# An attention and mixture-of-experts layer: the projections' split of x moved a chunk ahead, and query places for all four units of two chunks

## The chip, the cores and the metric

The kernel runs on one core of one Trainium2 chip. The metric is the device time in microseconds (us) of one execution of the whole program. Three runs of the kernel before are shown, and one further execution was taken by the hardware profiler; the profile's rows are of that one.

## The reference

The input x is [4, 2048, 512], that is N = 8192 tokens of 512 channels. One layer is computed in float32:

```python
q = (x @ Wq.T).reshape(b, t, H, D).transpose(0, 2, 1, 3)   # H = 16 heads of D = 32
k, v = x @ Wk.T, x @ Wv.T                                  # one head, shared by all
q, k = apply_rope(q), apply_rope(k[:, None])
probs = softmax(where(causal, q @ k.T * D ** -0.5, -inf))
x = layernorm(x + (probs @ v).reshape(b, t, HID) @ Wo.T)
out = silu(x @ sw1) * (x @ sw3) @ sw2 + routed experts (top 2 of 8)
x = layernorm(x + out)
```

(The lines are shortened; the rotation's angle depends on the head alone, so the kernel folds it into the weights.)

## The kernel before

The program is a row of stages, each with its own block of instructions per engine, and the engines meet at the end of each block: `projections` (lines 114 to 308), `attention` (from line 311), then the output projection with the norm, routing and the experts. The change touches `projections` alone.

**Tiling.** The tokens are taken in NCH = 16 chunks of CH = 512. Products are made nearly exact by splitting each factor into a rounded part and a rest and adding three products. So x arrives transposed in `xt`; ScalarE writes its rounded part `xh` (`round_x`, line 292), VectorE the rest `xl` (`rest_of_x`, line 264), and TensorE multiplies `wh`*`xh`, `wl`*`xh` and `wh`*`xl` (line 220). Each of the three tiles has two places, r = c % 2. A chunk is five units of 12 matmuls, each into a PSUM bank of its own: unit 0 holds the keys (three copies) and the values, units 1 to 4 (`NG` = 4) hold four heads of queries each. Then four transposes turn the values (line 226).

**What leaves a chunk.** Of unit 0, VectorE copies the keys to `kst` (line 272) and the values to `vt` (line 273), subtracts the rounded keys (line 275), and takes the turned values into `vst` (line 285). Of each query unit g, ScalarE writes the rounded part `qhi` (line 302) and VectorE the rest `qlo` (line 279). SyncE stores them: two stores of 256 KB for each query unit (line 161), one of `kst` (line 164; it has SR + 1 = 97 rows of 2048 bytes) and one of `vst` (line 165). GpSimd loads x (line 177).

**What orders it.** Everything is by hand-written waits on semaphores.
- `s_mm` counts TensorE's finished units, six for a chunk with the transposes, `s_ev` the emptied ones. TensorE waits before a chunk for `xl` (line 215), before each unit for its bank (line 217), and before the transposes for `vt` (line 223).
- `qhi` and `qlo` have two places each, g % 2. So ScalarE, before unit g, waits until both stores from that place have landed (line 301): units 2 and 3 wait for the stores of units 0 and 1 of the same chunk, units 0 and 1 for those of units 2 and 3 of the chunk before.
- `kst` and `vst` have two places, by chunk. VectorE waits on line 270 until the stores of chunk c - 2 have landed.
- The split of the next chunk's x stands in the middle of a chunk: ScalarE rounds x of c + 1 after its unit 1 (line 304), VectorE takes the rest after its unit 2 (line 282).
- GpSimd loads x of chunk c + 2 once the rest of chunk c is taken (line 176). After x of chunk 15, GpSimd waits for the stores of the first four chunks (lines 201 to 203) and then issues the first ten loads of `attention`, from the stored queries, keys and values (lines 204 to 206).

```python
158  sp.wait_ge(s_ev, UN * c + UN + 2 + g)
215  pe.wait_ge(s_xl, c + 3)
217  pe.wait_ge(s_ev, UN * c + n + 1)
223  wait_alone(pe, s_vt, c + 1)
270  dve.wait_ge(s_kv[r], 32 * i + 32)
294  act.wait_ge(s_mm, UN * c + UN)
301  act.wait_ge(s_q[g % 2], 32 * (NG // 2) * c + 32 * (g // 2) + 32)
```

Of the kernel before, what the change touches and what calls it, by code (L numbers as in the profile page):

```python
# [5 lines left out]
def build(nc, B, T, HID, H, F, NE, TOPK,  # L6
# [16 lines left out]
    f32, f32r, bf16, i32 = mybir.dt.float32, mybir.dt.float32r, mybir.dt.bfloat16, mybir.dt.int32  # L23
    ALU, ACT, AX = mybir.AluOpType, mybir.ActivationFunctionType, mybir.AxisListType
    ds = bass.ds

    P, PLOG = 128, 7
# [4 lines left out]
    NG = H // HG  # L32
    CH = 512
    NCH = N // CH
# [32 lines left out]
    def sb(stack, name, shape, dt=f32):  # L67
        return stack.enter_context(nc.sbuf_tensor(name, shape, dt))

    def wait_alone(eng, s, value):  # L70


        eng.wait_ge(s, value)
        eng.sem_inc(s_passed, 1)

    s_passed = sem(top, "s_passed")
    psum = top.enter_context(nc.psum_tensor("psum", [P, 8, 512], f32))
# [36 lines left out]
    def projections():  # L114
        with ExitStack() as st:
# [11 lines left out]
            kst = sb(st, "kst", [SR + 1, 2, CH], f32r)  # L127
            vt = sb(st, "vt", [P, CH])
            vst = sb(st, "vst", [P, 2, CH // P, D])
            qhi = sb(st, "qhi", [P, 2, CH], f32r)  # L130
            qlo = sb(st, "qlo", [P, 2, CH], f32r)
            s_w, s_wkv, s_rot, s_step = sem(st, "s1_w"), sem(st, "s1_wkv"), sem(st, "s1_rot"), sem(st, "s1_step")
            s_x = [sem(st, f"s1_x{r}") for r in range(2)]
            s_xh, s_xl, s_mm, s_ev = sem(st, "s1_xh"), sem(st, "s1_xl"), sem(st, "s1_mm"), sem(st, "s1_ev")
# [2 lines left out]
            s_q = [sem(st, f"s1_q{r}") for r in range(2)]  # L137
# [6 lines left out]
            @block.sync  # L144
            def _(sp):
                sp.dma_start(wq[:, :, :, :, :].rearrange("p c h e d -> p c (h e d)"),
                             wq_t.rearrange("(c p) n -> p c n", p=P)).then_inc(s_w, 16)
                sp.dma_start(cos[:, :, :], rope_cos).then_inc(s_w, 16)
                sp.dma_start(sin[:, :, :], rope_sin).then_inc(s_w, 16)
                sp.dma_start(w[:, :, 0:P], wkv_t.rearrange("(c p) n -> p c n", p=P)).then_inc(s_wkv, 16)  # L150
                for r in range(2):
                    sp.sem_inc(s_kv[r], 32)
                    sp.sem_inc(s_q[r], 32)
                with sp.Fori(0, NCH // 2) as i:
                    for r in range(2):
                        c = 2 * i + r
                        for g in range(NG):
                            sp.wait_ge(s_ev, UN * c + UN + 2 + g)
                            for part, src in ((0, qhi), (1, qlo)):
                                dst = q_dram[part, g].rearrange("j d n -> (j d) n")  # L160
                                sp.dma_start(dst[:, ds(c * CH, CH)], src[:, g % 2, :].bitcast(f32)
                                             ).then_inc(s_q[g % 2], 16)
                        sp.wait_ge(s_ev, UN * c + UN + UN)
                        sp.dma_start(k_dram[:, ds(c * CH, CH)], kst[:, r, :].bitcast(f32)).then_inc(s_kv[r], 16)
                        sp.dma_start(v_dram[:, ds(c * (CH // P), CH // P), :],
                                     vst[:, r, :, :]).then_inc(s_kv[r], 16)
                for r in range(2):
                    sp.wait_ge(s_kv[r], 32 + 32 * (NCH // 2))
                    sp.wait_ge(s_q[r], 32 + 32 * NCH * (NG // 2))

            @block.gpsimd
            def _(pool):
                x_cols = x_t.rearrange("(c p) n -> p c n", p=P)

                def load(c, r):
                    wait_alone(pool, s_xl, c + 1)
                    pool.dma_start(xt[:, r, :, :], x_cols[:, :, ds(c * CH, CH)]).then_inc(s_x[r], 16)

                load(0, 0)
                load(1, 1)  # L180
                pool.memset(ident[:, :], 0.0).then_inc(s_init, 1)
                pool.memset(mask_q[:, :, :], 0.0).then_inc(s_init, 1)
                pool.memset(mask_k[:, :, :], 0.0).then_inc(s_init, 1)
                pool.memset(zero[:, :], 0).then_inc(s_init, 1)
                pool.wait_ge(s_init, 4)
                pool.affine_select(out=ident[:, :], in_=ident[:, :], compare_op=ALU.not_equal, fill=1.0,
                                   base=0, pattern=[[-1, P]], channel_multiplier=1).then_inc(s_init, 1)

                pool.affine_select(out=mask_q[:, :, :], in_=mask_q[:, :, :], compare_op=ALU.is_ge, fill=MASKED,
                                   base=0, pattern=[[0, HG], [-1, P]], channel_multiplier=1).then_inc(s_init, 1)  # L190
                pool.affine_select(out=mask_k[:, :, :], in_=mask_k[:, :, :], compare_op=ALU.is_ge, fill=MASKED,
                                   base=0, pattern=[[0, HG], [1, P]], channel_multiplier=-1).then_inc(s_init, 1)
                pool.wait_ge(s_init, 7)
                pool.tensor_copy(identb[:, :], ident[:, :]).then_inc(s_init, 1)

                pool.dma_start(list_dram.rearrange("(p t) e -> p (t e)", p=P), zero[:, :]).then_inc(s_list, 16)
                with pool.Fori(1, NCH // 2) as i:
                    for r in range(2):
                        load(2 * i + r, r)
                pool.wait_ge(s_list, 16)  # L200
                for r in range(2):
                    wait_alone(pool, s_kv[r], 32 + 32 * (T // CH // 2))
                    wait_alone(pool, s_q[r], 32 + 32 * (T // CH) * (NG // 2))
                load_rounded(pool, qm_first, s_qm_first, 0)
                load_keys(pool, ks_first, km_first, vs_first, s_k_first, 0)
                load_queries(pool, qs_first, s_q_first, 0)
# [32 lines left out]
            def _(dve):  # L239
# [24 lines left out]
                def rest_of_x(c, r):  # L264
                    dve.wait_ge(s_xh, c + 1)
                    nc.vector.tensor_tensor(xl[:, r, :, :], xt[:, r, :, :], xh[:, r, :, :].bitcast(f32), ALU.subtract  # L266
                                            ).then_inc(s_xl, 1)

                def chunk(c, i, r, prepare):
                    dve.wait_ge(s_kv[r], 32 * i + 32)  # L270
                    dve.wait_ge(s_mm, UN * c + MM0 + 1)
                    nc.vector.tensor_copy(kst[0:SR, r, :], psum[0:SR, 0, :]).then_inc(s_k, 1)
                    nc.vector.tensor_copy(vt[SR:P, :], psum[SR:P, 0, :]).then_inc(s_vt, 1)
                    dve.wait_ge(s_k, c + 2)
                    nc.vector.tensor_tensor(kst[2 * D:SR, r, :], psum[2 * D:SR, 0, :],
                                            kst[2 * D:SR, r, :].bitcast(f32), ALU.subtract).then_inc(s_ev, 1)
                    for g in range(NG):
                        dve.wait_ge(s_hi, NG * c + g + 1)
                        nc.vector.tensor_tensor(qlo[:, g % 2, :], psum[:, 1 + g, :],
                                                qhi[:, g % 2, :].bitcast(f32), ALU.subtract).then_inc(s_ev, 1)  # L280
                        if g == NG // 2 and prepare:
                            rest_of_x(c + 1, 1 - r)
                    dve.wait_ge(s_mm, UN * c + MM0 + UN)
                    v_turned = psum[:, NG + 1, 0:CH // P * D].rearrange("p (j d) -> p j d", d=D)
                    nc.vector.tensor_copy(vst[:, r, :, :], v_turned).then_inc(s_ev, 1)
# [4 lines left out]
            @block.scalar  # L290
            def _(act):
                def round_x(c, i, r):
                    act.wait_ge(s_x[r], 16 * i + 16)
                    act.wait_ge(s_mm, UN * c + UN)
                    nc.scalar.activation(xh[:, r, :, :], xt[:, r, :, :], ACT.Copy).then_inc(s_xh, 1)

                def chunk(c, i, r, prepare):
                    for g in range(NG):
                        act.wait_ge(s_mm, UN * c + MM0 + 2 + g)

                        act.wait_ge(s_q[g % 2], 32 * (NG // 2) * c + 32 * (g // 2) + 32)
                        nc.scalar.activation(qhi[:, g % 2, :], psum[:, 1 + g, :], ACT.Copy).then_inc(s_hi, 1)
                        if g == NG // 2 - 1 and prepare:
                            round_x(c + 1, i + r, 1 - r)

                act.sem_inc(s_mm, MM0)
                round_x(0, 0, 0)
                chunks(act, chunk)
# [1349 lines left out]
```

## Time and profile before

| what | us |
|---|---|
| median of 3 runs | 4787.49 (4785.18 to 4787.62) |
| the profiled execution | 4784.89 |
| its span, first to last instruction | 4783.1 |
| TensorE busy in the span | 4383.3 (92%) |
| VectorE, ScalarE, GpSimd busy | 2587.2, 1949.3, 1942.4 |

The execution is 1.8 us longer than its span. A busy TensorE counts a matmul that runs at the lower clock as busy for longer. In the rows, PE is TensorE, DVE VectorE, ACT ScalarE, POOL GpSimd and SP SyncE; L220 is line 220 of the kernel; a "q" behind an engine marks its issuing side. In square brackets at the end of a timeline row stands how long the engine had been idle before it, and whose work ended that.

### The profile page before, as it was taken

How to read it: one execution, taken by the hardware profiler on the slowest of the kernel's cores; microseconds unless marked ns; L12 is line 12 of the kernel's file. 1: busy time of each engine (PE TensorE's matmuls, PEld its weight loads, DVE VectorE, ACT ScalarE, POOL GpSimd, SP SyncE). 2: the span in 40 equal slices, each digit the busy share in tenths (PEclk: the TensorE clock that was granted, in tenths of full speed). 3: DMA queues.
4: the chain of work that ended last, by engine and by line, in shares of the span. 5: the costliest groups of instructions: out<-in, count | busy, mean ns of one | idle time of the engine just before them, and what ended most of it. 6: DMA issues, size and time to landing. Idle time of an engine off the chain costs nothing. (4 is left out here: it accounts for less than half of the span.)

```text
span 4783.1 us, 74380 instructions
## 1 busy us (share of the span) xinstructions
PE 4383.3 (92%) x25547; PEld 2627.2 (55%) x25637; DVE 2587.2 (54%) x4264; ACT 1949.3 (41%) x3508; POOL 1942.4 (41%) x1367
## 2 busy tenths in 40 slices
PE   6776889999999999999998995989999999998999
PEld 5652223333333333333333554868888888877888
DVE  4336777778786888788772554312222222212777
ACT  1113446666665666666663111112222222222554
POOL 0003456666676677666673002621111111111555
PEclk9887889999999999999999997999999999999999
DMA  4454212233132332232213445221113211134555
GB/s 163 165 168 109 78 46 69 75 101 90 57 89 76 98 86 76 64 99 71 62 55 98 167 165 192 61 100 58 61 57 110 105 58 61 57 137 170 179 183 171
DMA packets 237609, 488.31 MB, mean 102 GB/s; under 512 B 27901, under 2 KB 97406, under 8 KB 233934
## 3 DMA queue, kind: packets, MB, share of 16 engines
q1 hardware_dynamic: 187698, 323.44, 19.2%
q0 software_dynamic: 49696, 161.96, 13.0%
q8 instruction: 140, 2.29, 0.2%
q14 instruction: 75, 0.61, 0.0%
HBM read 303.60 MB, written 181.18 MB: 101 GB/s over the span
## 5 line engine op out<-in xcount | busy, mean ns | idle before, releaser
L707 DVE TENSOR_REDUCE mparts<-psum 128x1 f32<-128x512 f32 (+2 forms) x2176 | 1347.8, 681 | 476.7 <-PE psum L584 282.6
L464 POOL TENSOR_TENSOR both<-probs 128x1024 f32<-128x1024 f32 x512 | 1218.2, 2400 | 745.4 <-ACT probs L656 744.5
L656 ACT ACTIVATE probs<-psum 128x512 f32<-128x512 f32 x2176 | 1187.9, 595 | 791.3 <-PE psum L557 588.8
L557 PE MATMUL psum<-qs,ks 97*128 97x512 f32 x2176 | 875.8, 475 | 15.7 <-DMA qs<-mrow 8.8
L557 PEld LDWEIGHTS psum<-qs,ks 97*128 97x128 f32 x2176 | 353.1, 194 | 708.2 <-ACT probs L656 562.5
L921 PE MATMUL psum<-wbuf,e_xh 128*128 x2176 | 641.5, 376 | 42.6 <-issue 41.1
L600 PE MATMUL psum<-probs,vs 128*32 128x512 f32 x4352 | 602.7, 627 | 1.8 <-ACT o_t L671 1.6
L921 PEld LDWEIGHTS psum<-wbuf,e_xh 128*128 128x128 f32 x2176 | 406.0, 190 | 99.8 <-issue 60.1
L1000 DVE SCALAR_TENSOR_TENSOR e_h<-psum,rlist,e_g 128x448 f32<-128x448 f32 x136 | 93.0, 684 | 675.9 <-ACT e_g L962 675.9
L1540 POOL COPY idx<-rlist 128x1 int32 x136 | 24.8, 183 | 956.0 <-PE psum L912 952.1
L584 PE MATMUL psum<-km,qm 32*128 32x512 f32 (+2 forms) x2816 | 289.8, 439 | 126.1 <-DVE mparts L707 109.9
L921 PE MATMUL psum<-wbuf,e_xl 128*128 x1088 | 402.9, 370 | 0.0
L962 ACT ACTIVATE e_g<-psum,rlist 128x448 f32<-128x448 f32 x136 | 86.3, 635 | 666.1 <-PE psum L921 666.1
L936 PE MATMUL psum<-wbuf,e_hh 112*128 x1088 | 353.0, 406 | 1.5 <-DVE e_hl L1011 1.5
L612 PE MATMUL psum<-both,ones 128*32 128x256 f32 x4096 | 336.6, 401 | 1.3 <-POOL both L464 1.3
L1358 PE MATMUL psum<-wbuf,e_xh 128*128 128x448 f32 x1024 | 299.0, 374 | 2.8 <-DVE e_xl L1438 2.8
L584 PEld LDWEIGHTS psum<-km,qm 32*128 32x128 f32 x2816 | 127.1, 190 | 316.1 <-DVE mparts L707 231.8
L718 DVE RECIPROCAL rden<-rden 128x128 f32<-128x128 f32 x256 | 239.9, 940 | 59.7 <-ACT rden L677 59.7
L1011 DVE TENSOR_TENSOR e_hl<-psum,e_hh 112x512 fp32r<-112x512 f32 x136 | 94.0, 691 | 300.4 <-ACT e_hh L971 300.4
L798 PE MATMUL psum<-wo,at 128*128 128x512 f32 x512 | 232.8, 598 | 17.0 <-DMA xs<-in_x 15.8
L220 PE MATMUL psum<-xh,wh 128*128 128x512 f32 x320 | 140.5, 439 | 97.3 <-DVE xl L266 97.3
L921 PEld LDWEIGHTS psum<-wbuf,e_xl 128*128 128x128 f32 x1088 | 206.8, 190 | 16.7
(183 smaller groups left out, 5402.9 us busy)
## 6 DMA issues: line engine op xcount, KB each, us to landing
wbuf<-w_dram SPq DMA_DIRECT2D x20, 2816.0 KB, 13.1
qs<-q_dram POOLq DMA_DIRECT2D x96, 512.0 KB, 7.0
r_dram<-y SPq DMA_DIRECT2D x136, 256.0 KB, 2.0
raw<-in_w_all SPq DMA_DIRECT2D x64, 396.0 KB, 4.0
w_dram<-whi SPq DMA_DIRECT2D x64, 396.0 KB, 2.4
w_dram<-wlo SPq DMA_DIRECT2D x64, 396.0 KB, 3.2
xt<-in_x_t POOLq DMA_DIRECT2D x16, 1024.0 KB, 7.3
q_dram<-qhi SPq DMA_DIRECT2D x64, 256.0 KB, 2.1
```

The lines of the kernel that those rows point to most:

```text
L464: pool.tensor_tensor(both[:, k % 2, u:u + 2, :], probs[:, a % RING, u:u + 2, :], probs[:, b % RING, u:u + 2, :], ALU.add).then_inc(s_both, 1)
L557: mm = nc.tensor.matmul(o, ks[batch(g) % 2][:, j * P:(j + 1) * P], qs[r][:, u * HG:(u + 1) * HG, column(g):column(g) + P], start=True, sto ...
L584: mm = nc.tensor.matmul(psum[:, max_bank(j), i * w:(i + 1) * w], qm[r][rows, h + i, cols], km[batch(g) % 2][rows, k:k + w], start=(i == 0 ...
L600: mm = nc.tensor.matmul(psum[u * D:(u + 1) * D, OUT, :], vs[batch(g) % 2][:, j, :], probs[:, p % RING, u, :], start=(j == 0), stop=(j == t ...
L612: mm = nc.tensor.matmul(psum[u * D:(u + 1) * D, DEN, col:col + width], ones[:, :], src[:, u, col:col + width], start=begin, stop=(end and ...
L656: nc.scalar.activation(probs[:, p % RING, u, :], psum[:, score_bank(n), :], ACT.Exp, scale=SCALE).then_inc(s_ex, 1)
L707: nc.vector.reduce_max(mparts[:, g % MB, j, h:h + n, c], psum[:, max_bank(j), :].rearrange("p (h w) -> p h w", w=w), axis=AX.X).then_inc(s ...
L718: nc.vector.reciprocal(r, r).then_inc(s_rden, 1)
L798: mm = nc.tensor.matmul(psum[:, 1, :], at[:, r, k, :], wo[:, k, :], start=(k == 0), stop=(k == HG - 1))
L921: mm = nc.tensor.matmul(psum[:, bank, 0:F], a[:, k, :], w(P, part, col + k * F, F), start=(k == 0 and n == 0), stop=(k == KC - 1 and n == 2))
L936: mm = nc.tensor.matmul(psum[:, YB, :], a[:, k, :], w(FP, part, W2 + k * HID, HID), start=(k == 0 and n == 0), stop=(k == KC - 1 and n == 2))
L1358: mm = nc.tensor.matmul(psum[:, bank, 0:F], a[:, c, :], weights(P, part, col + c * F, F), start=(c == 0 and m == 0), stop=(c == KC - 1 and ...
```

## The change

ScalarE rounds x of the next chunk before it takes the queries of this one, and VectorE takes the rest of x of the next chunk before it empties unit 0. `qhi` and `qlo` get a place for each of the four units of two chunks, so that ScalarE waits, at chunk c, for the eight query stores of chunk c - 2. The semaphores of the stores count by chunk. No instruction is added or taken away; two move, and a wait changes what it waits for.

```diff
--- before.py
+++ after.py
@@ -127,8 +127,11 @@
             kst = sb(st, "kst", [SR + 1, 2, CH], f32r)
             vt = sb(st, "vt", [P, CH])
             vst = sb(st, "vst", [P, 2, CH // P, D])
-            qhi = sb(st, "qhi", [P, 2, CH], f32r)
-            qlo = sb(st, "qlo", [P, 2, CH], f32r)
+
+            qhi = sb(st, "qhi", [P, 2, NG, CH], f32r)
+            qlo = sb(st, "qlo", [P, 2, NG, CH], f32r)
+
+            LQ = 2 * NG * 16
             s_w, s_wkv, s_rot, s_step = sem(st, "s1_w"), sem(st, "s1_wkv"), sem(st, "s1_rot"), sem(st, "s1_step")
             s_x = [sem(st, f"s1_x{r}") for r in range(2)]
             s_xh, s_xl, s_mm, s_ev = sem(st, "s1_xh"), sem(st, "s1_xl"), sem(st, "s1_mm"), sem(st, "s1_ev")
@@ -150,7 +153,7 @@
                 sp.dma_start(w[:, :, 0:P], wkv_t.rearrange("(c p) n -> p c n", p=P)).then_inc(s_wkv, 16)
                 for r in range(2):
                     sp.sem_inc(s_kv[r], 32)
-                    sp.sem_inc(s_q[r], 32)
+                    sp.sem_inc(s_q[r], LQ)
                 with sp.Fori(0, NCH // 2) as i:
                     for r in range(2):
                         c = 2 * i + r
@@ -158,15 +161,15 @@
                             sp.wait_ge(s_ev, UN * c + UN + 2 + g)
                             for part, src in ((0, qhi), (1, qlo)):
                                 dst = q_dram[part, g].rearrange("j d n -> (j d) n")
-                                sp.dma_start(dst[:, ds(c * CH, CH)], src[:, g % 2, :].bitcast(f32)
-                                             ).then_inc(s_q[g % 2], 16)
+                                sp.dma_start(dst[:, ds(c * CH, CH)], src[:, r, g, :].bitcast(f32)
+                                             ).then_inc(s_q[r], 16)
                         sp.wait_ge(s_ev, UN * c + UN + UN)
                         sp.dma_start(k_dram[:, ds(c * CH, CH)], kst[:, r, :].bitcast(f32)).then_inc(s_kv[r], 16)
                         sp.dma_start(v_dram[:, ds(c * (CH // P), CH // P), :],
                                      vst[:, r, :, :]).then_inc(s_kv[r], 16)
                 for r in range(2):
                     sp.wait_ge(s_kv[r], 32 + 32 * (NCH // 2))
-                    sp.wait_ge(s_q[r], 32 + 32 * NCH * (NG // 2))
+                    sp.wait_ge(s_q[r], LQ + LQ * (NCH // 2))
 
             @block.gpsimd
             def _(pool):
@@ -200,7 +203,7 @@
                 pool.wait_ge(s_list, 16)
                 for r in range(2):
                     wait_alone(pool, s_kv[r], 32 + 32 * (T // CH // 2))
-                    wait_alone(pool, s_q[r], 32 + 32 * (T // CH) * (NG // 2))
+                    wait_alone(pool, s_q[r], LQ + LQ * (T // CH // 2))
                 load_rounded(pool, qm_first, s_qm_first, 0)
                 load_keys(pool, ks_first, km_first, vs_first, s_k_first, 0)
                 load_queries(pool, qs_first, s_q_first, 0)
@@ -267,6 +270,8 @@
                                             ).then_inc(s_xl, 1)
 
                 def chunk(c, i, r, prepare):
+                    if prepare:
+                        rest_of_x(c + 1, 1 - r)
                     dve.wait_ge(s_kv[r], 32 * i + 32)
                     dve.wait_ge(s_mm, UN * c + MM0 + 1)
                     nc.vector.tensor_copy(kst[0:SR, r, :], psum[0:SR, 0, :]).then_inc(s_k, 1)
@@ -276,10 +281,8 @@
                                             kst[2 * D:SR, r, :].bitcast(f32), ALU.subtract).then_inc(s_ev, 1)
                     for g in range(NG):
                         dve.wait_ge(s_hi, NG * c + g + 1)
-                        nc.vector.tensor_tensor(qlo[:, g % 2, :], psum[:, 1 + g, :],
-                                                qhi[:, g % 2, :].bitcast(f32), ALU.subtract).then_inc(s_ev, 1)
-                        if g == NG // 2 and prepare:
-                            rest_of_x(c + 1, 1 - r)
+                        nc.vector.tensor_tensor(qlo[:, r, g, :], psum[:, 1 + g, :],
+                                                qhi[:, r, g, :].bitcast(f32), ALU.subtract).then_inc(s_ev, 1)
                     dve.wait_ge(s_mm, UN * c + MM0 + UN)
                     v_turned = psum[:, NG + 1, 0:CH // P * D].rearrange("p (j d) -> p j d", d=D)
                     nc.vector.tensor_copy(vst[:, r, :, :], v_turned).then_inc(s_ev, 1)
@@ -295,13 +298,12 @@
                     nc.scalar.activation(xh[:, r, :, :], xt[:, r, :, :], ACT.Copy).then_inc(s_xh, 1)
 
                 def chunk(c, i, r, prepare):
+                    if prepare:
+                        round_x(c + 1, i + r, 1 - r)
                     for g in range(NG):
                         act.wait_ge(s_mm, UN * c + MM0 + 2 + g)
-
-                        act.wait_ge(s_q[g % 2], 32 * (NG // 2) * c + 32 * (g // 2) + 32)
-                        nc.scalar.activation(qhi[:, g % 2, :], psum[:, 1 + g, :], ACT.Copy).then_inc(s_hi, 1)
-                        if g == NG // 2 - 1 and prepare:
-                            round_x(c + 1, i + r, 1 - r)
+                        act.wait_ge(s_q[r], LQ * i + LQ)
+                        nc.scalar.activation(qhi[:, r, g, :], psum[:, 1 + g, :], ACT.Copy).then_inc(s_hi, 1)
 
                 act.sem_inc(s_mm, MM0)
                 round_x(0, 0, 0)
```

## Rows read from the trace of the kernel before

**Rows 1.** Windows by stage: busy us of each engine, granted clock, DMA share, GB/s

```profile
core 0: us, PE busy (x) PEld busy (x) DVE busy (x) ACT busy (x) POOL busy (x), PEclk, DMA share, GB/s
25.30:357.20 331.90, 259.86 (x1024) 207.34 (x1024) 110.62 (x140) 64.17 (x78) 16.36 (x24) 0.85 0.51 167
357.20:372.80 15.60, 0.00 (x1) 0.00 (x0) 1.58 (x3) 1.15 (x2) 0.00 (x0) 0.56 0.25 85
```

**Rows 2.** Waits, 25 to 372 us: who for whom, us in total, times, longest

```profile
PE psum L220 <- DVE xl L266: 97.3, 16, 25.3
...
ACT qhi L302 <- DMA q_dram<-qlo: 79.3, 28, 19.0
```

**Rows 3.** Timeline of DVE: start us, us, line, what

```profile
89.95 0.69 DVE L272 CAST kst<-psum 96x512 fp32r<-96x512 f32 x1 [4.63 <-PE psum L220]
...
102.89 2.28 DVE L266 TENSOR_TENSOR xl<-xt,xh 128x2048 fp32r<-128x2048 f32 x1
...
110.50 0.69 DVE L272 CAST kst<-psum 96x512 fp32r<-96x512 f32 x1 [4.54 <-PE psum L220]
```

**Rows 4.** Timeline of ACT

```profile
101.65 0.60 ACT L302 ACTIVATE qhi<-psum 128x512 fp32r<-128x512 f32 x1 [3.81 <-DMA q_dram<-qlo]
102.99 0.60 ACT L302 ACTIVATE qhi<-psum 128x512 fp32r<-128x512 f32 x1 [0.75 <-DMA q_dram<-qlo]
...
321.27 0.60 ACT L302 ACTIVATE qhi<-psum 128x512 fp32r<-128x512 f32 x1 [19.01 <-DMA q_dram<-qlo]
...
339.30 0.60 ACT L302 ACTIVATE qhi<-psum 128x512 fp32r<-128x512 f32 x1 [1.84 <-DMA q_dram<-qlo]
```

**Rows 5.** Timeline of SP: issues of the kst store

```profile
44.79 0.32 SPq L164 DMA_DIRECT2D k_dram<-kst  x1
...
86.31 0.26 SPq L164 DMA_DIRECT2D k_dram<-kst  x1
...
290.45 0.25 SPq L164 DMA_DIRECT2D k_dram<-kst  x1
...
326.73 0.25 SPq L164 DMA_DIRECT2D k_dram<-kst  x1
...
361.10 0.25 SPq L164 DMA_DIRECT2D k_dram<-kst  x1
```

**Rows 6.** Timeline of PE

```profile
43.13 0.49 PE L220 MATMUL psum<-xh,wh 128*128 128x512 f32 x1 [0.69 <-DVE xl L266]
...
56.95 0.43 PE L226 MATMUL psum<-ident,vt 32*128 32x32 f32 x4
...
64.43 0.63 PE L220 MATMUL psum<-xh,wl 128*128 128x512 f32 x1
64.85 0.63 PE L220 MATMUL psum<-xl,wh 128*128 128x512 f32 x1
...
105.30 0.79 PE L220 MATMUL psum<-xh,wh 128*128 128x512 f32 x1 [4.10 <-DVE xl L266]
```

**Rows 7.** Window of one us (columns as in Rows 1)

```profile
100.00:101.00 1.00, 1.00 (x8) 0.61 (x6) 0.00 (x0) 0.00 (x0) 0.00 (x0) 1.00 0.06 25
```

**Rows 8.** DMA, 84 to 106 us: queue, packets, MB, share of 16 engines; issues

```profile
q0 software_dynamic: 272, 1.05, 16.8%
...
k_dram<-kst SPq DMA_DIRECT2D x1, 194.0 KB
```

**Rows 9.** DMA, 294 to 326 us: the queue of GpSimd's loads

```profile
q0 software_dynamic: 1130, 4.77, 62.0%
```

**Rows 10.** Timeline of POOL

```profile
294.27 1.99 POOL L100 DMA_DIRECT2D qs<-q_dram  x3
...
372.82 0.12 POOL L473 MEMSET ones<- 128x32 f32 x1 [76.57 <-POOLq L115]
```

**Rows 11.** Line 177, 25 to 360 us: from issue to landing

```profile
DMA to landing us min/median/max: 6.0/7.3/8.3
```

**Rows 12.** The page, DMA issues: KB each, us to landing

```profile
q_dram<-qhi SPq DMA_DIRECT2D x64, 256.0 KB, 2.1
```

## The prediction

> **What bounds the kernel now.** I read the views from the outside in. The windows by stage come first: the chunks of the projections take 25.3 to 357.2 us, and 15.6 us without a matmul follow before the next stage begins [rows 1]. TensorE is busy for 259.86 of the 331.90 us, at a granted clock of 0.85. The rest of the span, over 4400 us, is not touched, so all that can be won or lost lies in these 347.5 us. The reader is to see that the DMA share there is only 0.51: the 16 engines together are far from full.
>
> The waits come next [rows 2]. TensorE waits for `xl`, 97.3 us in 16 times, of which 25.3 are the start; ScalarE waits for the landing of `qlo` stores, 79.3 us. The timelines join the two. Take the chunk whose keys are copied at 89.95, the next one's at 110.50: a period of 20.55 us [rows 3]. ScalarE may write unit 2 only at 101.65, when unit 0's stores have landed, and unit 3 at 102.99 [rows 4]. VectorE takes `xl` after unit 2, from 102.89 for 2.28 us [rows 3]. TensorE starts at 105.30 after 4.10 us of idling [rows 6]. After such a wait its matmuls come 0.42 us apart (64.43 to 64.85); in the chunk from 43.13 to 56.95, which followed a wait of 0.69 us alone, 60 take 13.82 us, 0.23 each [rows 6]. Those are the levels of 1.2 and 2.4 GHz. A wait so costs its own time and some matmuls at half rate.
>
> Why do two stores of 256 KB land so late? The store of the keys was issued at 86.31, ahead of them [rows 5]. From 100 to 101 us the DMA share is 0.06, one engine of 16, at 25 GB/s [rows 7]. The keys are 97 rows of 2048 bytes, 198.7 KB: at 25 GB/s 7.95 us on one engine. Each query store puts a sixteenth of itself on that engine, behind the keys. Units 0 and 1 land 1.34 us apart (101.65, 102.99), which is what two stores cost there. I call it the key engine. The trace doesn't number the engines; that successive key stores take the same one is my reading, because the same store of the same shape is issued from the same queue each time.
>
> The Trainium skill, page "DMA: Bandwidth & Descriptors", section "Why a DMA increments its semaphore by 16 and not by 1", says that a store from SyncE runs on the largest number of engines up to 16 that divides its slowest dimension, and on the lowest-numbered ones. For 97 rows that is one engine, the same each time. It speaks against the larger gain below (the first rival): by it that rival is out and 4742 stands; were the engine another each time, 4684 would.
>
> **The change, part by part.**
>
> *The wait for `xl` goes.* The split of x for c + 1 comes in the first microseconds of chunk c, over ten ahead of its use. Its x was loaded two chunks ahead; a load lands in 8.3 us at most [rows 11], so nothing is late there. In front of the keys' copy the 2.28 us delay `vt`, for which TensorE waits only at its transposes, 13.82 us into a chunk; and ScalarE's rounding ends before unit 1 does. I cost both at nothing: the cover is the rest of the chunk's matmuls. If it were gone, 2.3 us a chunk.
>
> *The places.* ScalarE waits for the stores of chunk c - 2 in place of those issued half a chunk before. SyncE, which stores in order, is not held by it. VectorE's wait for the key stores of c - 2 (line 270) stays, and behind it `vt` and so the transposes are queued: this is what is late next.
>
> *TensorE alone* would need 13.82 + 0.43 = 14.25 us a chunk [rows 6].
>
> *The key engine* needs more. I price it by landings:
> - Without an x load, 326.73 (key issue) to 339.30 (ScalarE gets unit 2, so unit 0 has landed) is 12.57 us [rows 4, 5]. It holds the launch and landing of a store, 2.1 us for one with nothing ahead [rows 12], the keys and values, and unit 0. Keys and values: 12.57 - 2.1 - 1.34 = 9.13 us. Bounds: 7.95 by its bytes above; 9.8 if 0.7 of the 2.1 us (half of 1.34, a store's own transfer) are counted twice.
> - Four units: 4 x 1.34 = 5.36 us. A chunk: 14.49 us, hardly more than TensorE.
> - With an x load, 86.31 to 101.65 is 15.34 us, so the load adds 2.77. By the queue's share it holds each engine for more, 16.8% of 22 us = 3.70 [rows 8]. The first is net of what ran beside it, the second gross, and no row shows a load that falls into the middle of a key store, as it will. I take the mean, 3.23.
> - The ten loads of attention: 290.45 to 321.27 is 30.82 us [rows 4, 5]; less 12.57 and 2.77, 15.48. By share, 62.0% of 32 us = 19.84 [rows 9]. Mean, 17.66. They move from the end of chunk 12, where POOL issued the last of them at 294.27 [rows 10], to its beginning, and meet more stores; as work of the key engine they cost the same.
>
> So 14.49 + 3.23 = 17.7 us in a chunk with a load, against TensorE's 14.25: the key engine never runs dry from the first key store on (44.79, [rows 5]), and sets the end. From the last key store's issue to the next stage are 361.10 to 372.82 = 11.72 us [rows 5, 10]. The sum: 44.79 + 11.72 + 15 chunks x 14.49 (217.35) + 12 x loads x 3.23 (38.8; the first four are in before) + 17.66 = 330.3 us for the stage's end, against 372.82: 42.5 us less. Of this some 15 are the stall of the attention loads, now covered by stores further ahead; the rest is the key engine's idle 2 to 3 us of each period. The profiled execution took 4784.89, so 4742.4. The median of the runs is 2.6 us above that execution, within the range.
>
> With x at 2.77 and the loads at 15.48 the end is 322.6 and, with the keys at 7.95, 304.9: 4717. With 3.70, 19.84 and 9.8 it is 348.2: 4760. The key engine's bound thus gives 4717 to 4760.
>
> **The rivals.**
>
> *TensorE is the bound.* If the key stores spread over several engines in turn, each has slack, and chunks come 14.25 us apart: 43.13 - 0.69 = 42.44, + 15 x 14.25 = 256.2, + 15.6 for the tail = 271.8; 101 us less, 4684. For it: the mean share of 0.51. Against: every late landing fits one engine, and the same store from the same queue.
>
> *No gain.* The loads of x now fall under the key store. If one holds the key engine for as long as it takes to land, 6.0 to 7.3 us [rows 11], the period is 20.5 again: 322.6 + 12 x 3.23 to 12 x 4.53 = 361.4 to 377.0, so 4773 to 4789. For it: loads and key stores overlap more than before. Against: 2.77 and 3.70.
>
> *Slower: TensorE stays at half rate.* When the key engine sets the pace, TensorE waits in every chunk, at the transposes, at the first query unit or at both. If that leaves it at 1.2 GHz throughout, a chunk is 60 x 0.42 + 0.6 = 25.8 us: 42.44 + 15 x 25.8 + 15.6 = 445, 72 us more, 4857. It decides from about 33 of 60 matmuls at half rate (20.55 - 14.25 = 6.3, by 0.19). For it: 0.85 as it is, and rates that fall after waits of 4 us. Against: a TensorE that falls behind the key engine has no wait left, so its rate comes back; and 0.69 us of waiting cost no rate.
>
> That the change doesn't do what it says I see no room for: both waits named above are removed in the code.
>
> **How the numbers follow.** The key engine's bound has 0.76, TensorE's 0.09, no gain 0.09, half rate 0.06. The range takes the first case's bounds and a little of the third: 4715 to 4766. About 0.2%, 9.6 us, can be told from no change by a measurement of this kernel. Faster by more: 0.76 + 0.09 + 0.02 of the third = 0.87. Within: 0.07. Slower: 0.06.
>
> **What the changed profile would show.** Right: no wait of TensorE for `xl` after the first; key copies some 17.5 us apart from the third or fourth chunk on; VectorE's copy of the keys (line 272) or ScalarE's unit 0 waiting for stores; a DMA share near 0.6; `attention`'s first instruction near 330 us. The loads of attention would show no gap of 15 us in the copies that the chunks before don't make good. Wrong: copies 14 to 15 us apart (the first rival), 20 us (the second), or matmuls 0.42 us apart through whole chunks (the third).

## The result, and the profile after

The changed kernel takes 4711.18 us (median of 4 runs, 4708.92 to 4718.21), the kernel before 4787.56 us: a ratio of 0.9848, with a 95% interval of 0.9834 to 0.9862. The forecast was 4742, with a range from 4715 to 4766; the measured time lies below it. The direction and the mechanism were right, but the gain of 76 us is 1.8 times the 42.5 that were worked out. The profiled execution took 4711.46, its span 4709.7.

The windows by stage of the kernel after (columns as in [rows 1]):

```profile
25.30:142.00 116.70, 116.69 (x516) 94.41 (x517) 57.51 (x71) 32.34 (x40) 6.78 (x9) 1.00 0.64 220
142.00:220.00 78.00, 70.09 (x314) 56.43 (x312) 30.56 (x39) 20.77 (x25) 9.63 (x15) 1.00 0.67 224
220.00:252.00 32.00, 17.61 (x70) 14.17 (x71) 9.88 (x14) 4.48 (x6) 0.00 (x0) 0.73 0.73 192
252.00:285.00 33.00, 29.63 (x128) 23.87 (x126) 13.82 (x21) 6.19 (x9) 0.00 (x0) 0.95 0.52 192
285.00:301.90 16.90, 0.00 (x0) 0.00 (x0) 0.00 (x0) 0.00 (x0) 0.00 (x0) 0.53 0.17 62
```

Against [rows 1], TensorE is busy in all but 0.01 of the first 116.7 us, at the full clock (1.00 against 0.85). Idling begins only behind 142 us, most of it from 220 to 252. The stage ends at 301.9 instead of 372.8: 70.9 of the 73.4 us by which the span is shorter.

The waits from 25 to 302 us, and the changed kernel's timeline of the keys' copy on VectorE, of SyncE's store issues and of GpSimd:

```profile
DVE kst L277 <- DMA v_dram<-vst: 89.1, 11, 20.6
...
PE psum L223 <- DVE xl L269: 25.3, 1, 25.3
...
PE psum L229 <- DVE vt L278: 22.1, 5, 11.2
...
ACT qhi L306 <- DMA q_dram<-qlo: 15.3, 1, 15.3
```

```profile
74.45 0.68 DVE L277 CAST kst<-psum 96x512 fp32r<-96x512 f32 x1
...
88.88 0.69 DVE L277 CAST kst<-psum 96x512 fp32r<-96x512 f32 x1
...
104.52 0.69 DVE L277 CAST kst<-psum 96x512 fp32r<-96x512 f32 x1 [1.57 <-DMA v_dram<-vst]
...
120.14 0.69 DVE L277 CAST kst<-psum 96x512 fp32r<-96x512 f32 x1 [2.98 <-DMA v_dram<-vst]
...
135.76 0.69 DVE L277 CAST kst<-psum 96x512 fp32r<-96x512 f32 x1 [4.41 <-DMA v_dram<-vst]
...
201.75 0.69 DVE L277 CAST kst<-psum 96x512 fp32r<-96x512 f32 x1 [8.22 <-DMA v_dram<-vst]
...
221.31 0.69 DVE L277 CAST kst<-psum 96x512 fp32r<-96x512 f32 x1 [12.52 <-DMA v_dram<-vst]
...
248.99 0.69 DVE L277 CAST kst<-psum 96x512 fp32r<-96x512 f32 x1 [20.63 <-DMA v_dram<-vst]
...
261.99 0.69 DVE L277 CAST kst<-psum 96x512 fp32r<-96x512 f32 x1 [5.96 <-DMA v_dram<-vst]
...
275.11 0.69 DVE L277 CAST kst<-psum 96x512 fp32r<-96x512 f32 x1 [6.50 <-DMA v_dram<-vst]
```

```profile
43.93 0.32 SPq L167 DMA_DIRECT2D k_dram<-kst  x1
...
101.90 9.60 SPq L168 DMA_DIRECT2D v_dram<-vst  x1
...
216.93 23.00 SPq L168 DMA_DIRECT2D v_dram<-vst  x1
```

```profile
210.53 0.75 POOL L105 DMA_DIRECT2D qm<-q_dram  x1 [0.26 <-DMA q_dram<-qlo]
...
301.91 0.12 POOL L475 MEMSET ones<- 128x32 f32 x1 [85.50 <-POOLq L115]
```

What to see. Both waits of [rows 2] are gone but for the start (25.3 us) and one of 15.3 us. In their place VectorE's copy on line 277 (272 before, behind the wait of line 270) waits for the stores of chunk c - 2, 89.1 us in all, and behind it TensorE waits for `vt` before its transposes, 22.1 us: what the prediction named as late next.

From chunk 5 on (104.52) each copy of the keys starts when the value store of chunk c - 2 has landed, the last store of its chunk on the key engine. So the copies show that engine's pace. The regular steps tell its price: 15.62 us for a chunk beside one x load (104.52, 120.14, 135.76), 13.06 without one (248.99 to 275.11 is 26.12 for two). The steps between 135.76 and 221.31 are uneven. The copies at 74.45 and 88.88 are still TensorE's 14.2 us and a little apart, and TensorE itself idles only behind 142 us: an engine that falls behind by 1.4 us a chunk is felt when two chunks of places are used up, and `vt` is due only at a chunk's end. The attention loads, issued from 210.53, then cost the pair 221.31 to 248.99, 27.68 us.

### The profile page after: what moved, and what is told of

Same layout as the page of the kernel before. It is cut to its first block and busy times, and to the rows that moved or that the text cites. A ratio compares the mean times of both kernels' runs of the same rounds, so it can differ in the third digit from the quotient of the medians.

```text
span 4709.7 us, 74380 instructions
## 1 busy us (share of the span) xinstructions
PE 4355.7 (92%) x25547; PEld 2606.1 (55%) x25637; DVE 2587.5 (55%) x4264; ACT 1950.9 (41%) x3508; POOL 1944.6 (41%) x1367
## 5 line engine op out<-in xcount | busy, mean ns | idle before, releaser
L938 PEld LDWEIGHTS psum<-wbuf,e_hh 112*128 112x128 f32 x1088 | 194.4, 189 | 39.0 <-issue 1.8
```

Of the source, the lines that this page charges most:

```text
L938: mm = nc.tensor.matmul(psum[:, YB, :], a[:, k, :], w(FP, part, W2 + k * HID, HID), start=(k == 0 and n == 0), stop=(k == KC - 1 and n == 2))
```

## Experiments

Theory: one engine takes all 97 key rows of every chunk, query stores queue behind them, and it sets the pace. Rivals: SyncE's issuing sets the pace; all 16 engines together do; the engine is another each time. Runs of e1 to e4 stand beside one set of runs of the kernel before (median 4780.35), those of e5 to e8 beside another (4781.54).

**e1: keys dealt out to all engines**

```diff
-    k_dram = dram("k_dram", (SR + 1, N), f32)
+    k_dram = dram("k_dram", (112, N), f32)
...
-        eng.dma_start(k[:, :].bitcast(f32), k_dram[:, b * T:(b + 1) * T]).then_inc(s, 16)
+        eng.dma_start(k[:, :].bitcast(f32), k_dram[0:SR + 1, b * T:(b + 1) * T]).then_inc(s, 16)
...
-            kst = sb(st, "kst", [SR + 1, 2, CH], f32r)
+            kst = sb(st, "kst", [112, 2, CH], f32r)
...
-                nc.vector.memset(kst[SR:SR + 1, :, :].bitcast(f32), 1.0).then_inc(s_k, 1)
+                nc.vector.memset(kst[SR:112, :, :].bitcast(f32), 1.0).then_inc(s_k, 1)
```

> The changed kernel with the key store padded from 97 to 112 rows, so that its rows can be dealt out evenly to 16 DMA engines. Theory (one engine that takes all key rows sets the pace from chunk 5 on): the waits of line 277 for the store of chunk c - 2 vanish, key copies are 14.2 us apart up to the attention loads, each engine has 5.1 us of queries, 0.6 of keys and some 3 of x in 14.2 us; stage end about 262 us instead of 301.9, so about 4671 us (4665 to 4690). Rival 1 (SyncE, held 7 to 9 us in issuing each value store, sets the pace): the issue stays long and the time stays 4711. Rival 2 (bandwidth of all engines together): 15 more rows per chunk to move, 4711 to 4716.

Measured: 4668.62 us, ratio to before 0.9771 (0.9747 to 0.9794). With 31 KB more to move in each chunk the kernel is faster than the changed one (0.9848) and than the one before. A window of e1, then the keys' copy and GpSimd's first instruction of attention in its timelines:

```profile
43.00:229.00 186.00, 186.00 (x840) 150.66 (x839) 95.28 (x118) 54.64 (x66) 14.84 (x22) 1.00 0.75 247
```

```profile
201.62 0.68 DVE L277 CAST kst<-psum 96x512 fp32r<-96x512 f32 x1
...
215.83 0.68 DVE L277 CAST kst<-psum 96x512 fp32r<-96x512 f32 x1
...
232.09 0.69 DVE L277 CAST kst<-psum 96x512 fp32r<-96x512 f32 x1 [1.98 <-DMA v_dram<-vst]
```

```profile
259.71 0.12 POOL L475 MEMSET ones<- 128x32 f32 x1 [50.42 <-POOLq L115]
```

TensorE is busy without a gap for 186 us, copies are 14.21 us apart, the attention loads delay one of them by 2 us, and the stage ends at 259.7. The engines together carry 247 GB/s where they carried 220 to 224, so their sum was not the bound. Issuing was not either: the value store's issue by SyncE falls to 0.35 us (line 168, the median of 16; 7.31 after, 4.71 before), so its length was a consequence. The theory stands, and this is the version that beats both kernels.

**e5: every key store twice**

```diff
...
+                        sp.dma_start(k_spare[:, ds(c * CH, CH)], kst[:, r, :].bitcast(f32)).then_inc(s_kv[r], 16)
...
-                    dve.wait_ge(s_kv[r], 32 * i + 32)
+                    dve.wait_ge(s_kv[r], 48 * i + 48)
...
```

> The changed kernel with every key store issued twice, the second into spare DRAM: 97 more rows a chunk. Theory: both take the same engine, whose pace in the profile after is 13.05 us a chunk without an x load; by rows, 97 of 161 make 7.8 us of it. So 16 x 7.8 = 124 us more: key copies 20.9 us apart without and 24 us with an x load, time near 4835 us (4825 to 4845). By the price of the prediction (9.13 us for keys and values): 142 us more, 4853. If successive key stores took different engines: 4711 to 4725.

Measured: 4833.06 us, ratio to before 1.0111 (1.0091 to 1.0132). The keys' copy and GpSimd's first instruction of attention in its timelines:

```profile
255.99 0.69 DVE L279 CAST kst<-psum 96x512 fp32r<-96x512 f32 x1 [16.32 <-DMA v_dram<-vst]
...
279.39 0.69 DVE L279 CAST kst<-psum 96x512 fp32r<-96x512 f32 x1 [16.36 <-DMA v_dram<-vst]
...
338.99 0.69 DVE L279 CAST kst<-psum 96x512 fp32r<-96x512 f32 x1 [13.83 <-DMA v_dram<-vst]
...
359.75 0.69 DVE L279 CAST kst<-psum 96x512 fp32r<-96x512 f32 x1 [13.71 <-DMA v_dram<-vst]
```

```profile
422.97 0.12 POOL L477 MEMSET ones<- 128x32 f32 x1 [128.94 <-POOLq L116]
```

The stage ends 422.97 - 301.91 = 121.1 us later, 7.57 us for each of 16 extra key stores. So both stores of a chunk take the same engine, and 97 rows cost it about 7.6 us, not the 8.9 (142 / 16) that the prediction's price would make of them. Here the steps are regular: 20.76 without an x load (338.99 to 359.75), 23.40 with one (255.99 to 279.39), so 2.6 us for the load. Against the changed kernel's 13.06 and 15.62 the extra rows cost 7.7 to 7.8 a step.

By the rule of the Trainium skill that the prediction weighed ("DMA: Bandwidth & Descriptors", section "Why a DMA increments its semaphore by 16 and not by 1"), 112 rows, a multiple of 16, are dealt out to 16 engines, and 97, with no divisor from 2 to 16, go to one, the same for the second store. Both results agree with it: the spread store frees the engine (e1), and the second store adds its 7.6 us in full (e5).

**e6: every x load twice**, the second into a spare tile

```diff
                     pool.dma_start(xt[:, r, :, :], x_cols[:, :, ds(c * CH, CH)]).then_inc(s_x[r], 16)
+                    pool.dma_start(xsp[:, r, :, :], x_cols[:, :, ds(c * CH, CH)]).then_inc(s_x[r], 16)
...
-                    act.wait_ge(s_x[r], 16 * i + 16)
+                    act.wait_ge(s_x[r], 32 * i + 32)
```

> The changed kernel with every x load issued twice, the second into a spare tile that nobody reads. Theory: an x load costs the key engine 3.1 to 3.2 us, so twelve more cost 37 to 38 us and the start a few us more: about 4752 us (4745 to 4762), key copies 19.3 us apart where the key engine sets the pace. At 2.77 us, the net price in the prediction: 33 us; at 1.4 (16 packets beside 84 ns each): 17 us, 4728.

Measured: 4735.75 us, ratio 0.9908 (0.9886 to 0.9930): a miss. GpSimd's first instruction of attention in its timeline:

```profile
331.80 0.12 POOL L477 MEMSET ones<- 128x32 f32 x1 [87.09 <-POOLq L115]
```

The stage ends 29.9 us later; its first matmul starts 0.7 us later; the other 29.2 make 2.4 us for each of twelve loads. The 3.1 to 3.2 us of the expectation had been read from steps after 135.76, which are irregular and hold a part of the attention loads as well. The 2.4 is no exact price either: it rests on one execution, and the two runs of e6 lie 12.4 us apart, a microsecond for each load.

**e7: attention loads last**

```diff
-                    wait_alone(pool, s_kv[r], 32 + 32 * (T // CH // 2))
-                    wait_alone(pool, s_q[r], LQ + LQ * (T // CH // 2))
+                    wait_alone(pool, s_kv[r], 32 + 32 * (NCH // 2))
+                    wait_alone(pool, s_q[r], LQ + LQ * (NCH // 2))
```

> The changed kernel with the ten loads of attention held until all stores of the projections have landed. Theory: the key engine is rid of their 14.6 us, so the projections' stores end 14 to 15 us earlier (about 287 us), and the loads' own 15 to 20 us then lie open before the first matmul of attention: 4711 to 4722 us in all. If the loads cost the key engine their share of the queue, 19.8 us: 282.

Measured: 4717.55 us, ratio 0.9870 (0.9850 to 0.9889). Its timeline of GpSimd, two of its keys' copies, and the queue of GpSimd's loads between these two (packets, MB, share of 16 engines):

```profile
284.35 0.75 POOL L105 DMA_DIRECT2D qm<-q_dram  x1 [74.01 <-DMA v_dram<-vst]
...
307.44 0.12 POOL L475 MEMSET ones<- 128x32 f32 x1 [17.24 <-POOLq L115]
```

```profile
104.24 0.69 DVE L277 CAST kst<-psum 96x512 fp32r<-96x512 f32 x1 [1.62 <-DMA v_dram<-vst]
...
218.34 0.69 DVE L277 CAST kst<-psum 96x512 fp32r<-96x512 f32 x1 [9.47 <-DMA v_dram<-vst]
```

```profile
q0 software_dynamic: 2176, 8.39, 25.3%
```

The last store has landed by 284.35, 17.6 us ahead of the 301.91 at which the changed kernel's stage ends, of which perhaps 1 us is the end of the block. So the loads cost the key engine about 17 us, a little more than expected, and issued last they lie open: no gain.

With the attention loads out of the way, e7 also prices an x load over many chunks. From 104.24 to 218.34 are 114.10 us for seven chunks; 7 x 13.06 of them are the chunks' own work, and the queue moved 8.39 MB, eight loads of 1.05. That leaves 2.8 us for each.

**e2, e3, e4, e8: the two edits apart, with the key store as it was and spread.** e2 is the kernel before with e1's edit alone; e3 the changed kernel with the split of x put back into the middle of the chunk; e4 the kernel before with the split ahead and its two places; e8 is e4 with e1's edit. The core of e4 (of its counterpart on ScalarE, and of e3, the reverse, likewise):

```diff
                 def chunk(c, i, r, prepare):
+                    if prepare:
+                        rest_of_x(c + 1, 1 - r)
                     dve.wait_ge(s_kv[r], 32 * i + 32)
...
-                        if g == NG // 2 and prepare:
-                            rest_of_x(c + 1, 1 - r)
```

> The kernel before with the key store padded to 112 rows, nothing else. Theory: ScalarE's wait for the stores of half a chunk ago vanishes, TensorE waits about 0.7 us for xl in each chunk as in its second, period 15.0 us instead of 20.5; the attention loads still stall the two places for up to 15 us: 4688 to 4710 us. Rivals 1 and 2: 4787, no change.

> The changed kernel with the split of x put back into the middle of the chunk, so the new places alone. Theory: TensorE waits 0.7 us a chunk for xl while the key engine has slack (period 15.0 instead of 14.2), then the key engine's 16 us hold either way, so nearly the whole gain: 4711 to 4722 us. If the two edits each took a share of the wait: about 4750.

> The kernel before with the split of x moved ahead, places as before. Theory: ScalarE still waits for the stores that stand behind the keys; from key issue to key issue 15.3 us to unit 2, then 1.34 to unit 3, 1.3 for qlo and vst and 1.5 for SyncE, about 19.7 instead of 20.5 us a chunk, and the 15 us stall of the attention loads stays: 4772 to 4784 us. If the wait for xl was the main cost: about 4735.

> The kernel before with the split of x moved ahead and the key store padded to 112 rows, places as before. Theory: with the key engine gone two places are enough up to the attention loads, key copies 14.2 us apart, then a stall of about 12 us as in the kernel before with the spread store: stage end 271 to 275 us, 4680 to 4688. If the places are needed even so: key copies over 15 us apart and over 4700.

| kernel | key store | us | ratio to before (95%) |
|---|---|---|---|
| e4, split ahead | 97 rows | 4755.14 | 0.9950 (0.9932 to 0.9968) |
| e3, places | 97 rows | 4719.08 | 0.9875 (0.9848 to 0.9902) |
| both, the change | 97 rows | 4711.18 | 0.9848 (0.9834 to 0.9862) |
| e2, neither | 112 rows | 4690.12 | 0.9808 (0.9785 to 0.9831) |
| e8, split ahead | 112 rows | 4680.09 | 0.9793 (0.9777 to 0.9810) |
| e1, both | 112 rows | 4668.62 | 0.9771 (0.9747 to 0.9794) |

(The change's ratio is that of the first section, to its own runs of before.) e2, e3 and e8 fell where expected; e4 is faster than its 4772 to 4784. The places give most of the gain, since they let the key engine run on. The split ahead gives more than expected alone. Its chunk, by two issues of the key store and the ScalarE wait between them in e4's timelines:

```profile
101.34 0.26 SPq L164 DMA_DIRECT2D k_dram<-kst  x1
...
120.05 0.26 SPq L164 DMA_DIRECT2D k_dram<-kst  x1
```

```profile
116.19 0.60 ACT L304 ACTIVATE qhi<-psum 128x512 fp32r<-128x512 f32 x1 [12.61 <-DMA q_dram<-qlo]
```

The loop that the expectation wrote out is there, key issue to unit 2 to the next key issue, but its steps are 14.85 and 3.86 us, 18.7 in all, where 19.7 were expected; over 16 chunks that is most of the miss. With the keys spread, e2 gains 90 us without a further place and without the earlier split: one padded store is worth more than the change, and the change on top of it (e1 against e2) some 21 us.

## Why the prediction was off

**Right, by its steps.** The wait for `xl` vanished at no cost (one wait left, the start). The key engine set the end: the sum of its work from the first key store on gives the stage's end (below). The wait moved to the one of line 270, with the transposes behind it. TensorE alone ran at 14.2 us a chunk (14.25 forecast). The first rival (chunks 14.25 us apart throughout) held for TensorE until 142 us only, and e1 is what it looks like. The second (no gain) would have needed 6 us for an x load; 2.4 to 2.8 were measured. The third (half rate) did not come: the granted clock stood at 1.00 from 25 to 220 us. Behind that it fell, to 0.73 from 220 to 252, where TensorE idled most.

**Wrong: the term "keys and values: 9.13 us", and with it the 14.49 us of a chunk.** It came from one landing, 12.57 us from a key issue to ScalarE's unit 2, less 2.1 us for an unobstructed store and 1.34 for a unit. Under load the engine takes 13.06 us for the chunk; with the prediction's 5.36 for four units that leaves 7.70 for keys and values. e5 agrees, with 7.57 to 7.78 for the 97 rows. The bound by bytes, 7.95, which the prediction held as its lower end, was the better price, but still a little too high, and so was the range's lower end.

That landing was one behind a key store with no queue ahead of it. The packets of the kernel before in 1.5 us when its first rows move (328.0 to 329.5), and in a later stretch (330 to 334), show where the surplus lay. The counts are cumulative; a key row is a packet of 2048 bytes, so it counts under 8 KB but not under 2 KB:

```profile
DMA packets 102, 0.05 MB, mean 34 GB/s; under 512 B 11, under 2 KB 99, under 8 KB 102
...
DMA packets 66, 0.11 MB, mean 27 GB/s; under 512 B 2, under 2 KB 16, under 8 KB 66
```

In the first stretch 3 key rows start in 1.5 us, in the second 50 in 4 us, 0.08 us for each. At the later rate the first would have held 19, so some 1.3 us were lost there: nearly all of the 1.4 by which the term was too large. Where stores queue up this loss doesn't show: 97 rows at 0.08 us are 7.8, about what e5 measured. Why the first rows are slow was not tried: it may be that nothing was queued, or the value store beside them (88 of the 102 packets are of at least 512 bytes and under 2 KB).

**The sum again.** Forecast 330.3 for the stage's end, measured 301.9, so 28.4 us to find. Chunks: 15 x (14.49 - 13.06) = 21.5. x loads: 3.23 was the mean of two prices; the net one of 2.77 was the nearer, and at e7's 2.8 twelve loads make 5.2. Attention loads: 17.66 against about 17, 0.7. The first key store was issued at 43.93, not 44.79, 0.9. Together 28.3. That it comes so near is luck in part: at the 2.6 of e5 the x loads would make 7.6 and the sum 30.7, and the 17 is known to about a microsecond. The mechanism held, and its largest term was mis-sized by a tenth; but a gain is the difference of two large sums, here a stage of 347.5 us and an engine's work in it, and shows such a tenth many times larger.

**Also off:** copies 17.5 us apart "from the third or fourth chunk on" came as 14.2 for longer and then 15.6, with uneven steps after 135.76 (66.0 us for the four up to 201.75). And the stall of the attention loads was not covered by stores further ahead: the copies show it as one gap of 27.68 us, since the places were used up by the engine's lag when the loads came. The sum didn't suffer, as it counts the engine's work and not the gap.

## What to carry to other kernels

Before giving a slow transfer more buffers, look at which engines carry it: a DMA share of one sixteenth over microseconds can mean that one engine does the work of all, and here the query stores issued behind it waited on that engine. Rounding the number of rows up to a multiple of 16 gave more here than all the places and the earlier split. To price a queue that will run full, take its rate under load from bytes, or double one transfer; a landing time measured from an idle queue held some 1.3 us here that a full queue did not show.

## What the hardware showed that was not expected

SyncE's issue of a store of 64 KB took longer where the key engine was further behind: 0.35 us with the keys spread, 4.71 in the kernel before and 7.31 after (medians of 16), 9.60 at 101.90 and up to 23.00 beside the attention loads. An x load of 1 MB held every engine's queue for 3.70 us by its share [rows 8], but added only 2.4 to 2.8 us to an engine that was also emptying the store queue. So a part of a load's time on an engine seems to run beside the stores' there; no run takes the two apart.
